# Cross-attention and a routed feed-forward: sixteen expert tiles moved between the last routing steps

## The edit

The first 16 tiles of the 64 are taken from those that the first eleven batches fill completely. Their own table (`table_a`) is worked out in VectorE's steps 13 to 15 and made by TensorE and VectorE in step 15. SyncE loads these tiles once eleven batches are listed. Their tile steps (`early_step`) run on TensorE, ScalarE and VectorE: 0 to 2 in step 16, 3 to 5 in step 17, 6 to 19 after step 18, with one PSUM bank each for the transposed input, the transposed hidden rows and y. The main loop is left with 48 tiles in 3 turns; its table leaves out the tiles taken. GpSimd's loop over 64 results is as it was, behind the whole pipeline. GpSimd's copy `keep_x1` is gone (VectorE writes x1 at once), and in step 16 the reciprocal root of the last batch runs ahead of two of the list scatters.

```diff
-    TURNS = TILES // UNROLL
+    TURNS = TILES // UNROLL - 1
+    EARLY = UNROLL
+    SURE = 11
+        xT_early = oT_ps[:, 0, :]
+        hT_early = s_ps[1][:, 0:HS, :]
+        y_early = s_ps[0][:, 0, :]
...
 SyncE:
+            sp.wait_ge(table_a_ready, 2)
+            for r in range(ROWS):
+                sp.wait_ge(listed[r], 16 * TOP_K * len(range(r, SURE, ROWS)))
+            row_a = early_row(sp, 0, SPARE - P)
+            for s in range(EARLY):
+                sp.dma_start(xt[s][:, :], lists[bass.ds(row_a[s + LAG2], P), :]).then_inc(xt_in[s], 16)
...
             def tile_step(s, j, row):
-                if is_tile(s - UNROLL):
-                    sp.wait_ge(y_out[j], PER * (s - j))
+                sp.wait_ge(y_out[j], PER * (s - j))
...
 GpSimd:
                 if is_step(i, B):
                     dests(B - 3)
-                    lists_of(B - 3)
+                    row_is_whole(B - 3)
+                    list_k(B - 3, 0)
+                    rstd_of(B - 1)
+                    list_k(B - 3, 1)
+                    list_k(B - 3, 2)
...
-                if live(i - 1):
-                    rstd_of(i - 1)
-                    keep_x1(i - 1)
+                if live(i):
+                    if live(i - 1):
+                        rstd_of(i - 1)
...
 ScalarE, at the end of a step:
+                if is_step(i, B):
+                    for s in range(3):
+                        early_step(s)
+                if is_step(i, B + 1):
+                    for s in range(3, 6):
+                        early_step(s)
+                if is_step(i, B + 2):
+                    for s in range(6, EARLY + LAG2):
+                        early_step(s)
...
 VectorE:
+            def early_step(s):
+                if is_early(s - LAG2):
+                    k = s - LAG2
+                    dve.wait_ge(m_y, k + 1)
+                    if is_early(k - 2):
+                        dve.wait_ge(yg_ready, k - 1)
+                    nc.vector.tensor_tensor(y_sb[k % 2][:, :], y_early,
+                                            b2_sb[:, bass.ds(row_a[0][s], 1), :].rearrange("p a d -> p (a d)"),
+                                            ALU.add).then_inc(y_ready, 1)
+                if is_early(s - LAG1):
+                    k = s - LAG1
+                    dve.wait_ge(m_h, k + 1)
+                    nc.vector.tensor_tensor(hid[k % 2][:, :], h_ps[k % 2],
+                                            b1_sb[:, bass.ds(row_a[0][k + LAG2], 1), :].rearrange("p a h -> p (a h)"),
+                                            ALU.add).then_inc(hid_ready, 1)
...
                 if draining(i) or is_step(i, B + 1):
                     choose(i - 2)
+                if is_step(i, B):
+                    dve.wait_ge(table_a_ready, 2)
+                    row_a.append(early_row(dve, 1, E - 1))
+                    dve.wait_ge(b12_in, 32)
+                    for s in range(3):
+                        early_step(s)
+                if is_step(i, B + 1):
+                    for s in range(4, 6):
+                        early_step(s)
                 if is_step(i, B + 2):
                     slots(B - 1)
...
             nc.vector.tensor_scalar(entry[:, 1:2], t_expert[:, :], float(E - 1), None, ALU.min).then_inc(entry_ready, 1)
+            early_step(6)
+            early_step(7)
             dve.wait_ge(t_tab, 1)
             nc.vector.tensor_copy(table[0:1, :, LAG2:LAG2 + P],
                                   t_ps[0:1, 0:2 * P].rearrange("p (a t) -> p a t", a=2)).then_inc(table_ready, 1)
+            for s in range(8, EARLY + LAG2):
+                early_step(s)
             dve.wait_ge(table_ready, 2)
...
 TensorE:
+            def early_step(s):
+                if is_early(s):
+                    pe.wait_ge(xt_in[s], 16)
+                    if is_early(s - 1):
+                        pe.wait_ge(xtT_ready, s)
+                    nc.tensor.transpose(xT_early, xt[s][:, 0:D], ident[:, :]).then_inc(m_xT, 1)
+                if is_early(s - LAG2):
+                    k = s - LAG2
+                    pe.wait_ge(hidT_ready, k + 1)
+                    if is_early(k - 1):
+                        pe.wait_ge(y_ready, k)
+                    for c in range(HS):
+                        last = nc.tensor.matmul(y_early, hidT[k % 2][:, c, :],
+                                                w2_sb[:, bass.ds(row_a[0][s], 1), c, :].rearrange("p a d -> p (a d)"),
+                                                start=(c == 0), stop=(c == HS - 1))
+                    last.then_inc(m_y, 1)
+                if is_early(s - LAG1):
+                    k = s - LAG1
+                    pe.wait_ge(xtT_ready, k + 1)
+                    nc.tensor.matmul(h_ps[k % 2], xtT[k % 2][:, :],
+                                     w1_sb[:, bass.ds(row_a[0][k + LAG2], 1), :].rearrange("p a h -> p (a h)"),
+                                     start=True, stop=True).then_inc(m_h, 1)
+                if is_early(s - 2):
+                    k = s - 2
+                    pe.wait_ge(hid_ready, k + 1)
+                    if is_early(k - 1):
+                        pe.wait_ge(hidT_ready, k)
+                    for c in range(HS):
+                        last = nc.tensor.transpose(hT_early[:, c, :], hid[k % 2][:, c * P:(c + 1) * P], ident[:, :])
+                    last.then_inc(m_hT, 1)
...
+                if is_step(i, B + 1):
+                    early_step(3)
...
+                if is_step(i, B):
+                    pe.wait_ge(table_a_ready, 2)
+                    row_a.append(early_row(pe, 1, E - 1))
+                    pe.wait_ge(w_in, 32 * E)
+                    for s in range(3):
+                        early_step(s)
+                if is_step(i, B + 1):
+                    for s in range(4, 6):
+                        early_step(s)
...
             pipeline(step)
+            early_step(6)
+            early_step(7)
             pe.wait_ge(entry_ready, 2)
             for a in range(2):
                 last = nc.tensor.matmul(t_ps[0:1, a * P:(a + 1) * P], entry[:, a:a + 1], ident[:, :], start=True, stop=True)
             last.then_inc(t_tab, 1)
+            for s in range(8, EARLY + LAG2):
+                early_step(s)
             pe.wait_ge(table_ready, 2)
```

More of the change, by code:

```diff
@@ L49, in xattn_moe @@
     TILES = -(-TILES_MAX // UNROLL) * UNROLL
-    TURNS = TILES // UNROLL
+    TURNS = TILES // UNROLL - 1
+    EARLY = UNROLL
+    SURE = 11
+    assert (SURE * N * TOP_K - E * (P - 1)) // P >= EARLY and TILES_MIN > EARLY
     PER = 16 // UNROLL
@@ L151, in xattn_moe @@
         earlier_p = sb("earlier_p", [P, E, P // PART], BF16)
+        full = sb("full", [P, E], I32)
+        full_tiles = sb("full_tiles", [P, E], I32)
+        full_f = sb("full_f", [P, E])
+        full_ends = sb("full_ends", [P, E])
+        full_passed = sb("full_passed", [P, E])
+        full_starts = sb("full_starts", [P, E])
+        full_expert = sb("full_expert", [P, 1])
+        full_start = sb("full_start", [P, 1])
+        full_off = sb("full_off", [P, 1])
+        full_entry = sb("full_entry", [P, 2])
+        table_a = sb("table_a", [1, 2, LAG2 + EARLY], I32)
+        clipped = sb("clipped", [P, E + 1])
+        taken = sb("taken", [P, E + 1])
+        next_base = sb("next_base", [P, E])
+        row_base = sb("row_base", [P, 1])
+        left = sb("left", [P, E])
+        step_of = sb("step_of", [P, E])
         fill_list = sb("fill_list", [P, 1], I32)
@@ L281, in xattn_moe @@
         entry_ready = sem("entry_ready")
+        steps_of_ready = sem("steps_of_ready")
+        t_expert_done = sem("t_expert_done")
         table_ready = sem("table_ready")
+        t_full = sem("t_full")
+        full_step = sem("full_step")
+        full_entry_ready = sem("full_entry_ready")
+        t_tab_a = sem("t_tab_a")
+        table_a_ready = sem("table_a_ready")
+        taken_step = sem("taken_step")
+        edges_ready = sem("edges_ready")
         filled_in = sem("filled_in")
@@ L328, in steps, with early_row, is_early, was_tile @@
                         step(s + j, j, lambda before: row[j + LAG2 - before])
-            steps(0, 0, range(UNROLL))
+            steps(0, EARLY, range(UNROLL))
             with eng.Fori(1, TURNS) as turn:
-                steps(turn, UNROLL * turn, range(UNROLL))
+                steps(turn, UNROLL * turn + EARLY, range(UNROLL))
             if lag:
                 steps(TURNS, TILES, range(lag))
+        def early_row(eng, lane, most):
+            _, row = nc.values_load_multi_w_load_instructions(
+                table_a[0:1, lane, 0:LAG2 + EARLY], engines=[eng.engine], min_val=0, max_val=most,
+                skip_runtime_bounds_check_because="VectorE bounds the table's entries")
+            return row
         def draining(i):
             return is_step(i, B) or is_step(i, B + 1)
+        def is_early(s):
+            return 0 <= s < EARLY
         def is_tile(s):
+            return not isinstance(s, int) or EARLY <= s < TILES
```

(148 more changed lines are left out.)

118 lines of the change are left out of this document (66 added, 52 removed).

## What the kernel has to compute

```python
x = x + xattn(layernorm(x), ctx_1024, Wq, Wk, Wv, Wo, bo)      # softmax(q k^T / 8) v, then Wo
xn = layernorm(x)
raw_gate = softmax(xn @ gate)                                   # [16, 128, 16 experts]
_, topk_idx = top_k(raw_gate, 3)
mask = one_hot(topk_idx).sum(axis=2)
g = mask * raw_gate; g = g / maximum(sum(abs(g)), 1e-12)
hidden = relu(einsum('btd,edh->bteh', xn, W1) + b1)             # H = 256
expert_out = einsum('bteh,ehd->bted', hidden, W2) + b2
x = x + einsum('bte,bted->btd', g, expert_out)
```

## The kernel as it stood

| | us |
|---|---|
| median of 3 runs | 269.44 (269.42 to 270.31) |
| the profiled execution | 270.07, span 268.3 |
| busy in the span: PE, DVE, ACT, POOL | 214.4, 177.9, 161.3, 149.7 |

### One profiled run, no edit

One profiled execution on the slowest core, in us unless ns is written; L12 is line 12 of the kernel. 1 busy time (PEld: TensorE's weight loads), 2 busy tenths in 40 slices (PEclk: granted clock), 3 DMA queues, 4 the chain that ended last, 5 costly groups with the idle time before them and its releaser, 6 DMA issues.

```text
span 268.3 us, 6239 instructions
## 1 busy us (share of the span) xinstructions
PE 214.4 (80%) x1768; PEld 181.9 (68%) x1769; DVE 177.9 (66%) x671; ACT 161.3 (60%) x610; POOL 149.7 (56%) x194
## 2 busy tenths in 40 slices
PE   7829999999999999999752209989998998997000
PEld 7617788888888888888541108979987996995000
DVE  1785878998898888998964603655564554654076
ACT  2364889988888888988721103765665675664000
POOL 2498111555555666556588710776776776777200
PEclk9998999999999999999985556999999999999755
DMA  7801598112222222301011425233332333311395
GB/s 222 219 0 53 189 349 236 44 52 83 70 81 79 82 81 69 110 22 33 20 50 40 170 81 125 87 108 92 102 108 89 106 110 89 98 49 49 90 399 168
DMA packets 32010, 28.86 MB, mean 108 GB/s; under 512 B 4208, under 2 KB 29424, under 8 KB 31600
## 3 DMA queue, kind: packets, MB, share of 16 engines
q1 hardware_dynamic: 24816, 17.12, 22.5%
q0 software_dynamic: 3728, 8.46, 8.7%
q10 hardware_dynamic: 3440, 2.97, 3.4%
HBM read 17.97 MB, written 10.57 MB: 106 GB/s over the span
## 4 chain that ended last, share of the span: by engine, by line
PE 69%; DVE 12%; DMA 6%; issue 4%; POOL 3%; ACT 2%; SPq 1%; POOLq 0%; DVEq 0%; ACTq 0%
PE s_ps L1012 11%; PE s_ps L921 6%; PE o_ps L959 5%; PE q_ps L1019 5%; PE q_ps L871 5%; PE k_ps L1019 5%; PE oT_ps L932 5%; PE k_ps L871 4%; PE v_ps L886 4%; DVE x L854 4%; PE k_ps L893 3%; PE v_ps L1024 3%; PE oT_ps L1024 3%; PE q_ps L893 2%; PE t_ps L941 2%
## 5 line engine op out<-in xcount | busy, mean ns | idle before, releaser
L518 POOL DMA_INDIRECT results<-yg,xt x64 | 61.3, 958 | 33.9 <-issue 17.1
L473 POOL DMA_INDIRECT lists<-xrow,slot x48 | 55.2, 1149 | 39.0 <-DVE xrow L669 25.4
L545 ACT ACTIVATE prob<-s_ps,nmax 128x128 f32<-128x128 f32 x128 | 45.4, 372 | 15.6 <-DVE nmax L645 15.6
L610 ACT ACTIVATE yg<-y_sb,xt 128x128 f32<-128x128 f32 x64 | 25.7, 402 | 27.7 <-DVE y_sb L840 27.7
L1012 PE MATMUL s_ps<-w_sb,hidT 128*128 x256 | 39.7, 278 | 1.5 <-ACT hidT L613 1.5
L840 DVE TENSOR_TENSOR y_sb<-s_ps,b_sb 128x128 f32<-128x128 f32 x64 | 18.7, 292 | 30.1 <-PE s_ps L1012 29.7
L1012 PEld LDWEIGHTS s_ps<-w_sb,hidT 128*128 128x128 f32 x256 | 33.9, 193 | 2.4 <-issue 2.4
L641 DVE TENSOR_REDUCE smax<-s_ps 128x4 f32<-128x512 f32 x32 | 22.8, 712 | 9.1 <-PE s_ps L921 9.1
L545 ACT ACTIVATION_READ_ACCUMULATOR prob<-s_ps,nmax 128x1 f32 x128 | 26.8, 209 | 0.0
L793 DVE TENSOR_TENSOR prob<-prob,rsum 128x512 f32<-128x512 f32 x32 | 23.6, 736 | 1.1
L845 DVE TENSOR_TENSOR hid<-q_ps,b_sb 128x256 f32<-128x256 f32 x32 | 13.6, 425 | 13.2 <-PE q_ps L1019 9.2
(11 more groups left out here) (139 smaller groups left out, 510.6 us busy)
## 6 DMA issues: line engine op xcount, KB each, us to landing
xt<-lists SPq DMA_DIRECT2D x64, 65.0 KB, 1.8
w_sb<-in_L_ffn_W SPq DMA_DIRECT2D x32, 128.0 KB, 2.5
b_sb<-in_L_ffn_b SPq DMA_DIRECT2D x1, 2048.0 KB, 7.9
prod_sb<-results SPq DMA_DIRECT2D x4, 384.0 KB, 6.3
prod_sb<-results ACTq DMA_DIRECT2D x4, 384.0 KB, 7.1
lists<-filling ACTq DMA_DIRECT2D x1, 1040.0 KB, 9.9
b_sb<-in_L_ffn_b SPq DMA_DIRECT2D x1, 1024.0 KB, 11.3
results<-yg,xt POOLq DMA_INDIRECT x64, 2.2
```

The source lines that it names most:

```text
L473: pool.indirect_dma_start(lists, bass.IndirectOffsetOnAxis(ap=slot[q][:, k:k + 1], axis=0), xrow[b % ROWS][:, k, :], None).then_inc(listed ...
L518: pool.indirect_dma_start(results, bass.IndirectOffsetOnAxis(ap=xt[j][:, DEST:DEST + 1].bitcast(I32), axis=0), yg[j][:, :], None).then_inc ...
L545: last = nc.scalar.activation(prob[p][:, g, c, :], s_ps[g][:, c, :], ACT.Exp, bias=nmax[p][:, g, c:c + 1], scale=SCALE, accum_out=psum_row ...
L610: nc.scalar.activation(yg[k][:, :], y_sb[k % 2][:, :], ACT.Copy, scale=xt[k][:, GATE:GATE + 1]).then_inc(yg_ready, 1)
```

## Forecast, written ahead of the run

TensorE's work was taken as the first bound, GpSimd's scatters as a second, nearly equal. Gains of 5.9 and 4.1 us less 4.0 us make 6 us: 263.5 us forecast, from 257.5 to 268.0.

## On the chip

The kernel now needs 1.3% less time.

| | us |
|---|---|
| before, median of 4 runs | 269.69 (269.42 to 270.31) |
| changed, median of 4 runs | 266.29 (265.87 to 266.74) |
| ratio | 0.9871, 95% interval 0.9845 to 0.9897 |
| the profiled execution's span | 264.3 (268.3 before) |

A forecast was written before the change was run, and what follows sets the result against it.

The forecast's parts named there:

- Early work in the gaps: Steps 16 and 17, TensorE: early steps 0 to 5 hold four and a half tiles' worth at 1.31 us, gaining 5.9 us.
- Routing later by 6.5 us: After step 16: register load and half-clock matmuls overfill the gaps; remaining early tiles start at 156.1, 4.1 us ahead.
- Draining and refilling for 4 us: Between early tiles and main loop: draining one pipeline and filling the other, one bank each, costs an estimated 4 us.
- the early steps after step 18: The remaining early tiles on TensorE, started at 156.1 us, with a tile costing TensorE 1.31 us.
- GpSimd as the second bound: GpSimd's 64 result scatters behind the last list end at 242.5 against 249.7 before: 7 us gain at most.
- The removed copy against the table's small operations: Removed copy and earlier root give perhaps half a microsecond; the table's small operations in steps 13 to 15 take it again.

## Review

### Why the prediction was right in its direction and too high in its gain

The forecast was 263.5 us, a gain of 6 us with a range from 257.5 to 268.0; measured were 266.29 us and a gain of 3.4 us (1.3%), and 4.05 us (1.5%) in a second measurement. The profiled executions differ by 4.0 us.

**Main cause of the outcome.** TensorE's order of work sets the end, before and after: GpSimd, the nearest rival, waits for TensorE's tiles in both (11.85 us for the first tile before, 2.18 us behind the sixteenth after). The change moves TensorE's first tile from 160.17 to 142.59 us and tile 16 from 181.06 to 177.86 us; the last result scatter's DMA starts 4.2 us earlier, at 245.48 us. The gain is small beside the 17.6 us of head start because the early tiles run in gaps at half clock between waits, delay the routing, and are then cut off from the loop. With the early tiles' last four steps run inside the loop's first four the kernel took 261.96 us, ratio to the kernel before 0.9695 instead of 0.9853 to 0.9871: by the medians the break alone costs 4.3 us, as much as the change gained.

**Early work in the gaps: not settled in size.** The prediction put four and a half tiles' worth of work into the draining steps, 5.9 us. With all early steps moved behind step 18 the ratio was 0.9921 (0.9879 to 0.9963): no better time, though the lists ended 4.4 us earlier. So an earlier routing alone gains nothing. Whether the interleaving is worth its price is not shown: the 0.5% to 0.7% between the ratios lies within overlapping intervals, and is no more than the 1.9 us that VectorE lost around its register load in that kernel alone.

**Routing later by 6.5 us: near.** The count that opens step 18's routing came 5.7 us later and the last list 6.1 us later; in a second execution of the same kernel both came about 5 us later. The remaining early tiles started at 156.08 us, forecast 156.1, and that hit is part luck: the forecast added 6.5 us to the moment of the count, and the tiles start 0.8 us behind the count. The prediction named the register load and matmuls at half clock together. The load alone is 1.44 us in VectorE's queue on the chain from batch to batch, where the prediction counted about 1.05. With the load moved into a wait of 2.57 us that VectorE had anyway, and no instruction taken away, the kernel took 263.33 us, ratio 0.9740, where the unchanged order on the same chip had 0.9853. These 1.1% are more than the load's own length, and the surplus is not explained.

**Draining and refilling for 4 us: near.** That is the break above, 4.3 us by the medians. In the traces the loop's second turn starts 4.2 us earlier without it than in one execution of the changed kernel, and 2.4 us earlier than in another, where the clock held through the break.

**The mis-sized term: the early steps after step 18.** The prediction let them run at the old loop's mean of 1.31 us a tile, which with the break gave tile 16 at 156.1 + 20.9 - 5.9 + 4.0 = 175.1 us. It came at 177.86 us, and at 177.08 us in a second execution, 2.8 and 2.0 us late. The largest piece is a wait of 1.57 us (1.50 in the second), in which TensorE waited for an addition of VectorE that stood behind eleven small operations for the main table. With that addition ahead of them the wait was gone, 0.87 us came back as a wait for the table, and the way from the first of these steps to tile 16 took 21.0 us instead of 21.8 and 22.0; the ratio was 0.9801 (0.9766 to 0.9835), 0.5% to 0.7% lower. The steps also took 1.36 us each and not 1.31.

**Not in the sum: an early fall of the clock.** The loop wins time back, since its first four steps have no earlier tile to finish: its first turn took 19.9 us in one execution and 18.9 us in the other, against 20.9 us for the old loop's. The second turn then started 4.4 us ahead of the old loop's third in the one and 6.2 us in the other. The two executions run the same instructions in the same order. Where the lead is smaller, the granted clock fell to half at 133.4 us, 4.8 us sooner than in the other, and fell again in the break. So the forecast's gain of 6 us is nearly what this order gave in the execution where the clock held longer, and the sum had no term for its falling early or in the break. This rests on two traces and is not the whole account: another execution of the kernel took 266.22 us at a mean granted clock of 0.930, beside 264.44 us at 0.932 for the traced one. The medians, gains of 3.4 and 4.05 us, lie nearer the execution where the clock fell.

**GpSimd as the second bound: right as a bound, and not reached.** The prediction had the scatters end at 242.5 us if they ran without a pause, and set that against 249.7 us, which is where the last one starts in the kernel before; start against start the bound on the gain is about 8 us, not 7. Without a pause their last would have started at 241.5, and it started at 245.48, after waits of 2.18, 1.27 and 1.33 us at the loop's turns. It becomes the next limit only with the early tiles' last steps run inside the loop: last scatter at 241.26 us against 240.8 without a pause. There it pays to know what the 0.96 us of a scatter are. The Trainium skill, Perfetto Trace Analysis, section "DMA Instruction — SWDGE (GPSIMD)", says that such a slice ends when the descriptors are made and not when the data have moved. The trace agrees: the last slice is 0.96 us long, and its transfer ends 2.24 us after the slice's start.

**The removed copy against the table's small operations.** The prediction let the gain from the removed copy and the cost of the early table's operations in the full steps cancel. TensorE's wait in step 15 grew from 0.22 to 0.62 us; with four of the operations moved to step 16 the ratio was 0.9810 (0.9765 to 0.9855), a difference within the noise of these runs.

### What to carry to other kernels

Work put into the gaps of a serial chain delays the chain where it is issued in order ahead of the chain's next link: look for what stands between the last link and the next on each engine, a register load above all, and put it where that engine waits anyway. When a pipelined loop is split in two, let the tail of the first run inside the head of the second; here the break cost as much as the whole change gained. A small addition that another engine waits for goes ahead of a run of bookkeeping whose result is needed later. And one profile is one execution: two traces of this same kernel differ by 1.7 us in span, half of what the change gained.

### What the runs showed of the hardware

- A load of 20 table entries into VectorE's registers holds its queue for 1.44 us, and the profile can name another releaser for the wait: here it named TensorE's matmul, which ran from 144.80 to 145.86 us, while VectorE stayed idle until 146.72 us; with the load elsewhere the idle time of 1.67 us was gone. Right behind the main table's operations, in the kernel with no early work in steps 16 and 17, VectorE sat idle for 3.3 us around the same load.
- The moment at which the granted clock falls to its lower level (1.2 GHz) is not fixed by the program: 133.4 and 138.2 us in two executions of the same kernel, and in the pause just before 178 us it fell in the first and held in the second. From the matmuls for y in early step 7 (159.31 and 158.31 us) to the loop's second turn (197.74 and 195.93 us) the two took 38.4 and 37.6 us. The Trainium skill, TensorE: Matmul & The Clock Gate, Part 1, says of the clock's rise that the number of matmuls run at the lower level before it varies between runs of one kernel; these traces show that the moment of the fall varies too.
- TensorE's early steps took 1.36 us a tile at full clock where the loop took 1.21. Whether their single banks of PSUM or the arithmetic on registers cost it was not tried.
